# Router logits in four 32-column strips with the router held, a broadcast zero column, and new interleaving tables

**Profile.** One profiled execution on the slowest core, in us unless ns is written; L12 is line 12 of the kernel. 1 busy time (PEld: TensorE's weight loads), 2 busy tenths in 40 slices (PEclk: granted clock), 3 DMA queues, 4 the chain that ended last, 5 costly groups with the idle time before them and its releaser, 6 DMA issues.

```text
span 1958.7 us, 29423 instructions
## 1 busy us (share of the span) xinstructions
PE 1630.5 (83%) x10188; PEld 1169.2 (60%) x10188; DVE 1306.5 (67%) x3448; ACT 735.2 (38%) x1278; POOL 329.9 (17%) x379
## 2 busy tenths in 40 slices
PE   4676966697998889897998889897998889898868
PEld 4463654466665666566665666666665666565646
DVE  4774784368866787668866787658865787645542
ACT  0314411262343624452443624352343624334332
POOL 1131240003300232003400232003300232000000
PEclk8787997699999999998998999989998899998979
DMA  5120100001000110001000110001000110000000
GB/s 221 35 100 11 52 17 1 11 2 52 17 12 13 30 39 12 11 6 49 17 12 13 30 39 12 3 11 52 17 12 13 30 39 1 3 10 1 1 11 12
DMA packets 63790, 50.26 MB, mean 26 GB/s; under 512 B 4098, under 2 KB 62484, under 8 KB 62868
## 3 DMA queue, kind: packets, MB, share of 16 engines
q1 hardware_dynamic: 63636, 48.20, 7.7%
HBM read 42.95 MB, written 5.24 MB: 25 GB/s over the span
## 4 chain that ended last, share of the span: by engine, by line
PE 50%; DVE 28%; issue 10%; ACT 9%; POOL 2%; DMA 0%; DVEq 0%; SPq 0%; ACTq 0%; POOLq 0%
PE F L1562 9%; PE F L1586 8%; PE A L1345 7%; PE F L1345 3%; PE F L1605 3%; DVE area_s L1032 3%; PE A L1431 2%; PE A L1496 2%; DVE xs L1090 2%; PE A L1505 2%; PE A L1487 2%; DVE xd L1011 2%; ACT hT L687 2%; ACT u_ring L818 1%; PE F L1618 1%
## 5 line engine op out<-in xcount | busy, mean ns | idle before, releaser
L1586 PEld LDWEIGHTS F<-ffn_w,u_ring 128*128 128x128 f32 x2688 | 348.1, 200 | 95.7 <-issue 61.9
L1586 PE MATMUL F<-ffn_w,u_ring 128*128 128x128 f32 x2688 | 370.4, 287 | 20.2 <-DVE rt L1187 13.3
L1562 PE MATMUL F<-gl,ffn_w 128*128 128x512 f32 x672 | 347.1, 643 | 33.8 <-ACT u_ring L818 21.0
L818 ACT ACTIVATE u_ring<-F,ffn_c 128x512 f32<-128x512 f32 x336 | 224.6, 689 | 191.3 <-PE F L1562 188.7
L1562 PEld LDWEIGHTS F<-gl,ffn_w 128*128 128x128 f32 x672 | 121.8, 203 | 161.8 <-issue 93.6
L1237 DVE SCALAR_TENSOR_TENSOR fo<-F,gates,fo 128x128 f32<-128x128 f32 x448 | 125.6, 342 | 80.6 <-PE F L1586 77.8
L1345 PE MATMUL A<-hT,w_in 128*128 128x128 f32 (+1 forms) x704 | 159.1, 377 | 0.0
L577 POOL TENSOR_TENSOR area_v<-tails,ones 128x12 f32<-128x12 f32 x48 | 15.0, 312 | 719.0 <-ACT hT L687 709.1
L1345 PEld LDWEIGHTS A<-hT,w_in 128*128 128x128 f32 x704 | 100.6, 203 | 37.3 <-issue 37.2
L643 POOL TENSOR_TENSOR x<-gate_bc,out_bias 128x1024 f32<-128x1024 f32 x24 | 59.2, 2468 | 276.4 <-DVE x L982 227.1
L1345 PE MATMUL A<-lin_w,hT 128*128 128x512 f32 (+1 forms) x256 | 91.0, 498 | 16.6 <-DVE ygq L1162 16.2
(11 more groups left out here) (244 smaller groups left out, 3016.8 us busy)
## 6 DMA issues: line engine op xcount, KB each, us to landing
area_v<-decays SPq DMA_DIRECT2D x24, 512.0 KB, 3.7
eb<-decays SPq DMA_DIRECT2D x64, 128.0 KB, 3.0
ffn_w<-in_ffn_w SPq DMA_DIRECT2D x2, 3208.0 KB, 16.5
x<-in_x SPq DMA_DIRECT2D x8, 512.0 KB, 4.3
ygq<-decays SPq DMA_DIRECT2D x8, 512.0 KB, 4.2
out<-x SPq DMA_DIRECT2D x8, 512.0 KB, 3.1
xs<-in_wmod SPq DMA_DIRECT2D x1, 1536.0 KB, 8.2
ffn_w<-in_wmod SPq DMA_DIRECT2D x1, 1536.0 KB, 15.4
```

Of the source, the lines that this page charges most:

```text
L818: act.activation(u[j % RING][:, :], F[j % 2][:, :], ACT.Gelu, bias=ffn_c[y][:, col:col + 1]).then_inc(u_made[y].sem, 1)
L1562: pe.matmul(F[j % 2][:, :], w[:, c0:c0 + P], gl[:, :], start=True, stop=True).then_inc(hid_raw[y].sem, 1)
L1586: last = pe.matmul(F[2 + n % 2][:, t], u[j % RING][:, t], w[:, c0:c0 + L], start=(j == js[0]), stop=(j == js[-1] and not shared))
```

**Timings so far.**

- median of 3 runs: 1957.52 us (1955.28 to 1958.95)
- profiled execution, its own time: 1960.38 us
- span in the profile: 1958.7 us
- TensorE matmuls busy: 1630.5 us, 83%
- TensorE weight loads busy: 1169.2 us, 60%
- VectorE busy: 1306.5 us, 67%
- ScalarE busy: 735.2 us, 38%
- GpSimd busy: 329.9 us, 17%
- chain that ended last: TensorE 50%, VectorE 28%, issue 10%, ScalarE 9%
- mean granted TensorE clock: 0.923

**Computes.**

```python
h = x @ down_w + down_b                       # 256 -> 128
logits = x @ router_w + router_b - COST_LAMBDA * cost    # 256 -> 8
probs = jax.nn.softmax(logits, axis=-1)
topv, topi = jax.lax.top_k(probs, TOP_K)
gate = jax.nn.softmax(topv, axis=-1)
...
acc = acc + (_gelu(_gelu(hm) @ w1 + b1) @ w2 + b2)   # for every expert
```

**Modification.** The router's weights are padded to 32 columns and become the stationary operand: for each sequence r they fill the 32-column strip r of the array, and 128 tokens move through, so that the four sequences' logits stand as 32-row strips in F2, channels on the rows. ScalarE copies that 128x128 tile into lgT, a part of the ring buffer u[5], and TensorE transposes it back behind the down-projection into F2's next 128 columns, where VectorE reads 8 of every 32. The scans of the two attention parts take their zeros from one column, broadcast, in place of a 128x128 tile. AHEAD0 and AHEAD1 have new numbers with the same sums.

```diff
--- before.py
+++ after.py
@@ -68,7 +68,7 @@
 W_UP = W_DOWN + KD * L
 W_CORE = W_UP + D
 W_ROUT = W_CORE + KD * D
-W_S1 = W_ROUT + KD * NE
+W_S1 = W_ROUT + KD * HW
 W_S2 = W_S1 + L
 W_E1 = W_S2 + L
 W_E2 = W_E1 + NT * P
@@ -157,7 +157,7 @@
         ident = ident2[:, 0:P]
         upto = sb("upto", P, P)
         ones = sb("ones", P, P)
-        zeros = sb("zeros", P, P)
+        zero = sb("zero", P, 1)
         bg_half = sb("bg_half", P, 1)
         block8 = sb("block8", P, LG)
         parity = sb("parity", P, 2)
@@ -246,6 +246,7 @@
         ghT = v3(gh, KD)
         gl = sb("gl", P, B * P)
         u = [u_ring[:, k * B * P:(k + 1) * B * P] for k in range(RING)]
+        lgT = u[5][:, 0:P]
         fo = sb("fo", P, B * L)
         foT, res_f = gl, (u[2], u[3])
 
@@ -361,6 +362,8 @@
         out2_raw = signal("out2_raw", B)
 
         dve_f = [Chain(ctx, nc, f"dve_f{y}", 13) for y in range(2)]
+        lgT_raw = [signal(f"lgT_raw{y}", 1) for y in range(2)]
+        lgT_made = [signal(f"lgT_made{y}", 1) for y in range(2)]
         logit_raw = [signal(f"logit_raw{y}", 1) for y in range(2)]
         rt_max = [signal(f"rt_max{y}", 1) for y in range(2)]
         rt_exp = [signal(f"rt_exp{y}", 1) for y in range(2)]
@@ -543,7 +546,7 @@
                 clear(lst[r])
             clear(gates)
             clear(v1)
-            clear(zeros[:, :])
+            clear(zero[:, :])
             clear(b2sel[:, :])
             for e in range(NE):
                 clear(iota8[:, e:e + 1], float(e))
@@ -805,6 +808,8 @@
                 for slot in FFN_SLOTS[part.start:part.stop]:
                     what, n = slot[0], slot[1:]
                     if slot == "down":
+                        act.wait_ge(*lgT_raw[y](blk))
+                        act.activation(lgT, F[2][:, 0:P], ACT.Copy).then_inc(lgT_made[y].sem, 1)
                         act.wait_ge(*lh_raw[y](blk))
                         act.activation(gl[:, :], F[3][:, :], ACT.Gelu, bias=ffn_c[y][:, C_DOWN:C_DOWN + 1]
                                        ).then_inc(gl_made[y].sem, 1)
@@ -999,7 +1004,7 @@
                                                  ).then_inc(dt_made.sem, 1)
                     if m == 2:
                         dve.wait_ge(*da_made(blk))
-                        c.step(dve, blk, dve.tensor_tensor_scan(dt_e, dt_a, zeros[:, :], 1.0, ALU.mult, ALU.add))
+                        c.step(dve, blk, dve.tensor_tensor_scan(dt_e, dt_a, bc(zero[:, :], P, P), 1.0, ALU.mult, ALU.add))
                         dve.memset(dt_a[:, 0:1], 0.0)
                         dve.tensor_scalar(dt_n, ident[:, :], dt_e[:, P - 1:P], None, ALU.mult).then_inc(de_made.sem, 1)
                     dve.wait_ge(*xbc_in(blk, m))
@@ -1098,7 +1103,7 @@
                 dve.wait_ge(*lg_tanh(blk))
                 c.step(dve, blk, dve.tensor_scalar(lg[:, :], lg[:, :], 0.5, 0.5, ALU.mult, ALU.add))
                 c.step(dve, blk, dve.tensor_scalar(lg[:, :], lg[:, :], 0.8, 0.9995, ALU.max, ALU.min))
-                c.step(dve, blk, dve.tensor_tensor_scan(gp[:, 0, :], lg[:, :], zeros[:, :], 1.0, ALU.mult, ALU.add))
+                c.step(dve, blk, dve.tensor_tensor_scan(gp[:, 0, :], lg[:, :], bc(zero[:, :], P, P), 1.0, ALU.mult, ALU.add))
                 dve.reciprocal(gp[:, 1, :], gp[:, 0, :])
                 dve.tensor_scalar(gp[:, 2, :], ident[:, :], gp[:, 0, P - 1:P], None, ALU.mult).then_inc(gp_made.sem, 1)
                 yield
@@ -1181,7 +1186,7 @@
 
                 def logits():
                     dve.wait_ge(*logit_raw[y](blk))
-                    c.step(dve, blk, dve.tensor_tensor(e3, v3_(F[2][:, 0:B * NE], B),
+                    c.step(dve, blk, dve.tensor_tensor(e3, v3_(F[2][:, P:2 * P], B)[:, :, 0:NE],
                                                        bc(router_bias[y][:, :].unsqueeze(1), P, B, NE), ALU.add))
                     c.step(dve, blk, dve.tensor_reduce(rm[0][:, :], e3, AX_X, ALU.max))
                     dve.tensor_tensor(e3, e3, bc(rm[0][:, :].unsqueeze(2), P, B, NE), ALU.subtract
@@ -1538,12 +1543,16 @@
                     if slot == "down":
 
                         pe.wait_ge(*hT_made[g](blk, B - 1))
-                        for r in range(B):
-                            last = over_d(F[2][:, r * NE:(r + 1) * NE], lambda k: h[:, k, r * P:(r + 1) * P],
-                                          lambda k: w[:, W_ROUT + k * NE:W_ROUT + (k + 1) * NE])
-                        last.then_inc(logit_raw[y].sem, 1)
+                        for k in range(KD):
+                            for r in range(B):
+                                last = pe.matmul(F[2][r * HW:(r + 1) * HW, 0:P], w[:, W_ROUT + k * HW:W_ROUT + (k + 1) * HW],
+                                                 h[:, k, r * P:(r + 1) * P], start=(k == 0), stop=(k == KD - 1),
+                                                 tile_position=(0, r * HW))
+                        last.then_inc(lgT_raw[y].sem, 1)
                         over_d(F[3][:, :], lambda k: w[:, W_DOWN + k * L:W_DOWN + (k + 1) * L],
                                lambda k: h[:, k, :]).then_inc(lh_raw[y].sem, 1)
+                        pe.wait_ge(*lgT_made[y](blk))
+                        pe.transpose(F[2][:, P:2 * P], lgT, ident[:, :]).then_inc(logit_raw[y].sem, 1)
                     elif slot[0] == "hidden":
                         for j in slot[1:]:
                             if j == 0:
@@ -1674,16 +1683,16 @@
 
 ALL, HEAD, TAIL = range(len(FFN_SLOTS)), range(17), range(17, len(FFN_SLOTS))
 
-AHEAD0 = [3, 6, 7, 0, 3, 3, 0, 1, 0, 3, 10,
-          0, 0, 0, 0,
+AHEAD0 = [4, 5, 5, 0, 0, 5, 1, 3, 1, 5, 4,
+          3, 0, 0, 0,
           1, 2, 1, 1,
-          0, 0, 1, 4,
-          4, 2, 4]
-AHEAD1 = [1, 8, 5, 4, 2,
-          3, 3, 2, 0, 3, 0, 0,
+          0, 1, 4, 1,
+          5, 0, 4]
+AHEAD1 = [2, 7, 5, 5, 1,
+          3, 3, 1, 0, 3, 1, 0,
           5, 0, 1, 0, 1, 0, 1,
-          1, 1, 0, 0, 0, 0, 1,
-          3, 4, 3, 3, 0, 1]
+          1, 1, 0, 0, 0, 0, 0,
+          3, 4, 5, 2, 0, 1]
 FIRST_AHEAD0 = [0, 2, 6, 5, 4, 1, 1, 2, 2, 0, 5, 3, 3, 1, 2, 2, 2, 1, 2, 4, 2, 1, 2, 1, 1, 1]
 LAST_AHEAD1 = [0, 4, 3, 8, 3,
                4, 1, 1, 1, 6, 0, 0,
@@ -1725,6 +1734,9 @@
     def over_p(*vecs):
         row = np.concatenate([v.reshape(1, -1) for v in vecs], 1)
         return np.ascontiguousarray(np.broadcast_to(row, (P, row.shape[1])))
+
+    def widened(w):
+        return np.concatenate([w, np.zeros((w.shape[0], HW - w.shape[1]), np.float32)], 1)
 
     def by_strip(v):
         padded = np.zeros((B, HW), np.float32)
@@ -1747,7 +1759,7 @@
     for y in range(2):
         g = {k[len(f"L{y}_ffn_"):]: v for k, v in f.items() if k.startswith(f"L{y}_ffn_")}
         arrays[f"ffn_w{y}"] = np.concatenate(
-            [halves(g["down_w"]), g["up_w"], halves(g["core_w"]), halves(g["router_w"]), g["shared_w1"],
+            [halves(g["down_w"]), g["up_w"], halves(g["core_w"]), halves(widened(g["router_w"])), g["shared_w1"],
              g["shared_w2"]] + [g[f"e{e}_w1"] for e in range(NE)] + [halves(g[f"e{e}_w2"]) for e in range(NE)], 1)
         arrays[f"ffn_c{y}"] = np.concatenate(
             [g["down_b"].reshape(P, 1), g["shared_b1"].reshape(P, 1)]
```

**Effect.**

| | before | after |
|---|---|---|
| median | 1958.95 us (1955.28 to 1960.06, 5 runs) | 1941.53 us (1935.49 to 1945.78, 5 runs) |
| profiled execution, its own time | 1960.38 us | 1941.53 us |
| span in the profile | 1958.7 us | 1939.8 us |
| mean granted TensorE clock | 0.923 | 0.936 |

What follows compares the result with a forecast made beforehand. TensorE was taken to limit at the head of an expert pass: 35.4 - 12.0 - 4.4 = 19.0 us net, of which 13 to 14 us were expected at the end. Predicted 1944 us, range 1927 to 1963.

Steps and rivals of the forecast that it cites:

- The step from 19 us of matmul time to 13 or 14 us of gain: Whole kernel: of TensorE's net 19 us, 13 to 14 us reach the end, since part of the chain is VectorE's.
- TensorE's own time: Head of 16 expert passes: 35.4 us of 8-column matmuls go, 12.0 us strips and 4.4 us transposes come, net 19.0 us.
- ScalarE's copy should hide: Head of each pass: the copy fits in ScalarE's idle time at the Gelu, 41.9 us, 2.6 us in each of 16 passes.
- the chain of waits: Head of an expert pass: runs through all 20 router and down-projection matmul records, 3.70 and 3.52 us, then the Gelu.
- Later logits: Behind the down-projection: logits come about 1.1 us later, so TensorE's 13.3 us wait for the router's maximum may grow a few us.
- The zero column: Scans of the attention parts: the broadcast column moves the same elements, so it was given nothing.
- The tables: Loop order: new numbers reorder 12 stretches, which no profile row prices; they make most of the forecast range.
- The feared extra wait in each of 12 stretches: Reordered loop stretches: one 2.6 us wait each, 31 us, plus 5 us from later logits, gives 1974.5 us; slower: chance 0.16.

**Why the prediction was right, and where steps of it missed.**

**The outcome and its cause.** The forecast was 1944 us, 13 to 14 us faster, and the kernel took 1941.53 us, 17.4 us faster (ratio 0.991, 0.9886 to 0.9934). The cause is the strip form of the router. With the strips and the old tables the kernel took 1942.25 us (ratio 0.9932), and with the new tables and the old form 1957.74 us (0.9993, 0.9982 to 1.0003), beside 1958.95 us. The strips shorten TensorE's matmul time at the head of a pass, that is, in the router and the down-projection that it begins with; with half of the old router's matmuls left out, and nothing else changed, the kernel took 1945.92 us. The step from 19 us of matmul time to 13 or 14 us of gain had the wrong picture, as told below, and the granted clock, which was not in the sum, had a part in the total; that the total came so near is in part luck.

**TensorE's own time: as summed.** The prediction put the 8-column matmuls at 35.4 us, the strips at 12.0 us from the same form elsewhere in the kernel, and the transposes at 4.4 us: net 19.0 us. The trace has 35.4, 11.6 and 4.9 us: 18.9 us. The way of pricing is worth keeping: a form that already runs in the kernel has its price in the old profile. The Trainium skill, TensorEngine Tiling (Array Packing), section When to Use Tiling, names this very exchange, stationary and streaming operands swapped and four column tiles for a dimension of 32; the strips' mean of 0.73 us a pass (11.6 / 16) against 2.21 us agrees with it.

**"ScalarE's copy should hide": wrong in one pass of each round.** The argument was that ScalarE stood idle at the Gelu behind the down-projection in all 16 passes, 2.6 us each. That was a mean over unequal waits. The two passes of a round in the kernel before:

```profile
931.11 0.69 ACT L809 ACTIVATE gl<-F,ffn_c 128x512 f32<-128x512 f32 x1 [0.27 <-PE F L1345]
...
1031.32 0.69 ACT L809 ACTIVATE gl<-F,ffn_c 128x512 f32<-128x512 f32 x1 [2.67 <-PE F L1345]
```

In the first of them ScalarE had been waiting for VectorE at a Square that stands ahead in its program, and came free only 0.27 us before the Gelu could start. In the kernel after the copy stands behind that Square; it starts 2.45 us after the strips are ready, and TensorE waits 0.85 us for it, 5.1 us in six such passes. There the attention work behind the head comes 3.57 us after the head's start, beside 3.61 us before: nothing is gained for TensorE. With copy and transpose left out it comes after 2.58 us. At equal granted clock the short stretch of a loop round takes 99.5 us without the turning back and 100.0 us with it; in the long stretch no difference shows (117.9 us at a clock of 0.97 without it, 117.8 us with it). The prediction also had the chain of waits go on through the Gelu in both passes that it read; in the first it went from the down-projection straight to the attention's transposes, and only in the second through the Gelu.

**"Of 19 us I expect 13 to 14, since part of the chain is VectorE's": a near miss in size, and the wrong picture.** It took one gain, 19 us over 16 passes, and a share of it. The passes differ by kind. The table has, for the two profiled executions, the time from the head's start to the next attention or expert matmuls on TensorE:

| passes | before | after | gain each |
|---|---|---|---|
| three at half clock (in the start and the end) | 7.97, 7.97, 7.70 us | 5.57, 5.57, 5.52 us | 2.2 to 2.4 us |
| six in the rounds, copy late | 3.61 us | 3.57 us | 0.04 us |
| six in the rounds, copy in time | 3.51 us | 3.15 us | 0.36 us |
| one behind the last round | 4.45 us | 3.34 us | 1.1 us |

By these distances (an estimate, since later waits can swallow a gain) the heads give some 10.5 us of the 18.9 us of span, and the three passes at half clock alone 7.0 us. In the six passes with the copy in time it is VectorE that limits now: the transposes behind the head wait 0.49 us for its scaled queries and keys.

```profile
1031.12 0.60 PE L1476 MATMUL A<-ident,xs 128*128 128x128 f32 x4
```

```profile
1019.20 0.66 PE L1481 MATMUL A<-ident,xs 128*128 128x128 f32 x4 [0.49 <-DVE xs L1134]
```

These are the transposes before and after; the heads start at 1027.61 and 1016.05 us. The five loop rounds with 10 passes differ by 1.9 us in the two executions, the start with the first round's first stretches by 10.2 us, and the end by 6.8 us. In the short stretch of a round the turning back takes back about half: with the new tables and at granted clock 1.00 it takes 100.5 us with the old form, 99.5 us with strips alone and 100.0 us with strips and turning back.

A pass at half clock, before:

```profile
378.48 3.58 PE L1345 MATMUL F<-ffn_w,hT 128*128 128x8 f32 x16 [2.56 <-ACT hT L687]
381.91 3.76 PE L1345 MATMUL F<-hT,ffn_w 128*128 128x512 f32 x4
386.45 3.78 PE L1562 MATMUL F<-gl,ffn_w 128*128 128x512 f32 x4 [0.78 <-ACT gl L809]
...
1892.43 3.58 PE L1345 MATMUL F<-ffn_w,hT 128*128 128x8 f32 x16 [2.99 <-ACT hT L687]
```

```profile
382.00:386.00 4.00, 3.67 (x5) 1.06 (x4) 0.00 (x0) 0.29 (x1) 0.00 (x0) 0.50 0.00 0
386.00:390.00 4.00, 3.55 (x4) 1.51 (x5) 0.00 (x0) 2.03 (x3) 0.00 (x0) 0.50 0.00 0
```

and after:

```profile
373.44 1.08 PE L1548 MATMUL F<-hT,ffn_w 128*32 128x128 f32 x16 [2.57 <-ACT hT L690]
374.45 3.78 PE L1350 MATMUL F<-hT,ffn_w 128*128 128x512 f32 x4
...
379.01 1.98 PE L1571 MATMUL F<-gl,ffn_w 128*128 128x512 f32 x4 [0.57 <-ACT gl L814]
...
1875.67 1.08 PE L1548 MATMUL F<-hT,ffn_w 128*32 128x128 f32 x16 [3.00 <-ACT hT L690]
```

```profile
374.00:378.00 4.00, 4.00 (x16) 1.47 (x9) 0.00 (x0) 1.56 (x2) 0.00 (x0) 0.50 0.00 0
378.00:382.00 4.00, 3.43 (x11) 1.82 (x10) 0.00 (x0) 3.27 (x5) 0.00 (x0) 0.96 0.00 0
```

The 16 router records took 3.58 us at a granted clock of 0.50, which is 1.2 GHz, and the strips 1.08 us. From the head's start to the first experts it was 7.97 us and is 5.57 us. And the four expert records behind it took 3.78 us before and 1.98 us after, where the clock is back at 0.96 on the way to 2.4 GHz. The stretch between two marks that holds this pass is 215.0 us before and 211.5 us after; with the strips and the old tables it is 211.6 us, with the old form and the new tables 215.1 us; 2.4 us of it is the head. With half of the old router's matmuls left out the head came down too, to 6.26 us, but the stretch took 214.8 us: 1.5 us more went by ahead of that head, so a gain at a head need not reach the end of its stretch.

Beside the heads there is a fall of the clock that no longer comes. The first stretch behind the loop's last mark is 77.5 us at 0.96 before and 74.3 us at 1.00 after, and with the strips and the old tables 73.6 us at 1.00; without the strips it stays under 1.00, with the new tables (77.0 us at 0.98) and with half of the router's matmuls (76.7 us at 0.96) alike. The other stretches of the start and the end are each 2.6 to 3.9 us shorter at a clock that is higher by 0 to 0.03, or unchanged; of two of them, 3.9 and 3.7 us, the heads at half clock are 2.4 and 2.2 us, and the rest was not taken apart.

**The clock, which the prediction left out.** TensorE's busy time fell by 35.8 us (1630.5 to 1594.7), and the router is only 18.9 us of it, while the mean granted clock rose from 0.923 to 0.936. Which groups of matmuls get the low clock is also a matter of order: the experts' second layers, which the change doesn't touch, fell from 370.4 to 361.6 us, but with the new tables alone they took 358.4 us, and the attention's input projection rose from 159.1 to 165.9 us. So what one group gained is not the gain of the clock. The clock goes with the scatter between runs: the strip form with the old tables ran at 1937.86 to 1942.42 us with a clock of 0.931 to 0.936, and at 1952.28 to 1959.03 us with 0.919 to 0.923. So single profiles must not be subtracted without looking at the clock. The kernel after showed no run of the upper kind in nine; why is open, and with it whether the new tables help by that. The Trainium skill, TensorE: Matmul & The Clock Gate, section What's actually happening, says that TensorE's default is the halved clock and that activity releases it. The levels of 0.50 and 1.00 in these traces agree; that an engine busy in the profile keeps the clock does not follow, as the last section shows.

**Later logits and the wait for the router's maximum.** The prediction let this wait grow by a few us because the logits come later. It grew from 13.3 to 19.5 us, but it is 14.3 us with the strips alone and 18.5 us with the tables alone, and it stays at 19.5 us with copy and transpose left out. The size was right and the reason wrong.

**The zero column and the tables.** Nothing was given to the zero column, and the scans took 418 and 424 ns before, 423 and 425 ns after, 8 times each. The tables had only widened the range; alone they gave 0.9993. They moved waits from one place to another: the one for VectorE's scaled queries and keys went from 35.8 to 23.0 us, the one for its values at the output matmuls from 14.9 to 28.9 us. The feared extra wait in each of 12 stretches didn't come.

**What to carry to other kernels.**

A matmul with few moving columns cost here what its weight load cost (35.4 us for the 8-column matmuls of the old router, 35.2 us for their weight loads), so make the wide operand move and put the narrow one in strips; price it by a form that the kernel already runs. When the result has to be turned back over another engine, look at what stands ahead of the copy in that engine's order, not at how long the engine is idle on the mean. And compare stretches at equal granted clock: here a real cost of 0.5 us in a stretch was covered by a step of 1.7 us from the clock.

**What the runs showed of the hardware that was not expected.**

With the router's matmuls issued twice, TensorE was busy without a gap (3.60 of 3.60 us, granted clock 1.00) with 8-column matmuls, and the four records of the down-projection right behind them ran at a mean granted clock of 0.62 in 3.04 us, where they take 1.96 us at 1.00. In 10 of the 12 passes of the loop's six rounds the down-projection took 2.58 to 3.60 us in that kernel, where all 12 took 1.96 us before. Busy time in the profile is thus no guarantee of the clock. Over the kernel the down-projection went from 36.5 to 49.9 us, and the kernel took 64.5 us more for 34.5 us of added matmuls. In the old kernel's pass at the same place, with half as many such matmuls, the down-projection took 1.96 us.
